# Dense experts replaced by routed experts, begun inside the last attention panel, with indirect transfers on GpSimd

### What is the reference?

```python
def _L1_ffn_ref(x, Wg, bg, bias, W1, b1, W2, b2):
    x_flat = x.reshape(-1, D_MODEL)                      # 4096 x 128
    gate_logits = x_flat @ Wg + bg + bias                # 8 experts
    topk_vals, topk_idx = jax.lax.top_k(gate_logits, TOP_K)      # TOP_K = 2
    topk_w = jax.nn.softmax(topk_vals, axis=-1)
    combine = (jax.nn.one_hot(topk_idx, NUM_EXPERTS, dtype=x.dtype) * topk_w[..., None]).sum(axis=1)
    h = jax.nn.relu(jnp.einsum('td,edh->teh', x_flat, W1) + b1)  # W1: 8 x 128 x 256
    y = jnp.einsum('teh,ehd->ted', h, W2) + b2                   # W2: 8 x 256 x 128
    out = jnp.einsum('ted,te->td', y, combine)
    return out.reshape(x.shape)
...
x = x + _L1_gnn_ref(_layernorm(x, axis=-1), adj, L1_gnn_W, L1_gnn_a)
x = x + _L1_ffn_ref(_layernorm(x, axis=-1)[None], L1_ffn_Wg, ...)[0]
```

### Which lines change?

Only the two chosen experts of a token are computed. While an attention panel of layer 1 runs, the panel two or more before it is normalised, gated, its two experts are chosen and counted, and each token gets a slot in a list of its expert. GpSimd then sends the panel's rows (two f16 parts and a code of the token) to those slots in HBM, 8 indirect transfers of 128 rows a panel. The lists come in two parts: panels 0 to 4, and 5 to 7. Each part is cut in tiles of 128 slots of one expert, with room for partly filled ones: 48 and 32 tiles, 20 groups of 4. SyncE reads the tiles at addresses counted on the chip; TensorE turns them, takes the weights at column offsets held in registers, and multiplies. GpSimd writes each tile of results to its tokens' rows in HBM with an indirect transfer (80 of them), SyncE reads them back in token order, VectorE weighs and adds them, and SyncE and ScalarE's queue store the output. Group 0 begins inside the last attention panel, and the routing of panels 5 to 7 is finished between the groups. GpSimd makes the sends of panels 5 to 7 ahead of its first scatter of results. The attention loops of layer 1 are written out over the panels; those of layer 0 stay loops. Semaphores of finished stages are cleared and used again.

The diff is cut to its core; where removed lines are left out, they are lines of the kernel above.

```diff
+FIRST = PANELS - 3
+PART_PANELS = (range(FIRST), range(FIRST, PANELS))
+PART_TOKENS = tuple(len(r) * PW for r in PART_PANELS)
+PART_TILES = tuple(2 * len(r) * SUB + E for r in PART_PANELS)
...
+SLOT_TILES = sum(PART_TILES)
+ROWS_KEPT = 3
+SLOT_GROUPS = SLOT_TILES // SUB
+GROUPS_FIRST = PART_TILES[0] // SUB
...
+        def choose(dve, v):
+            dve.wait_ge(logits_in, v + 1)
+            t = range(SUB * v, SUB * v + SUB)
+            for k in t:
+                last = nc.vector.max(top8[:, k, :], logits[:, k, :])
+            route_link(last)
+            for k in t:
+                last = nc.vector.max_index(idx8[:, k, :], top8[:, k, :], logits[:, k, :])
+            route_link(last)
+        def count(dve, v):
...
+        def place(dve, v):
+            part = int(v >= FIRST)
+            dve.wait_ge(ranks_in, v + 1)
+            here = next_row_of[:, part]
+            route_link(nc.vector.tensor_tensor(at_row, rank[:, 0:SUB], next_row_of[:, part:part + 1, :]
+                                               .to_broadcast((P, SUB, E)), ALU.add))
+            grown = nc.vector.tensor_tensor(here, here, rank[:, SUB], ALU.add)
...
+        def send(pool, v):
+            pool.wait_ge(placed, v + 1)
+            pool.wait_ge(part_low, v + 1)
+            for n in range(2 * SUB):
+                nc.gpsimd.indirect_dma_start(
+                    out=xs[:, :], out_offset=bass.IndirectOffsetOnAxis(ap=slots[:, v, n:n + 1], axis=0),
+                    in_=xrow[:, v % ROWS_KEPT, n % SUB, :], in_offset=None).then_inc(sent[v % ROWS_KEPT], 16)
...
+            def after_masks(dve, w, j):
+                if j == 1 and w >= 3:
+                    place(dve, w - 3)
+                elif j == 2 and w >= 2:
+                    choose(dve, w - 2)
+                elif j == 3:
+                    finish(dve, w - 1)
+                elif j == 4:
+                    dve.wait_ge(summed_used, w + 1)
+                    panel_stats(dve, w - 1)
+                    panel_moments(dve, w - 1)
+                elif j == 5:
+                    panel_root(dve, w - 1)
+                    if w >= 2:
+                        count(dve, w - 2)
+                elif j == 6 and w == PANELS - 1:
+                    ends.append(tile_table(dve, 0, table_chain[0]))
+                elif j == 7 and w == PANELS - 1:
+                    tile_ends(dve, 0, ends[0])
...
+                def begin_panel(w):
+                    if w >= 3:
+                        pe.wait_ge(acc_out, 4 * w + 2)
+                        ranks(pe, w - 3, lambda a, b: PS[:, 3, a:b])
+                    pe.wait_ge(acc_out, 4 * w + 1)
+                    pe.wait_ge(const_low, 1)
+                    turn_panel(pe, w - 2, 0)
+                def first_visit(w):
+                    for m in range(2):
+                        if m == 1:
+                            pe.wait_ge(logits_in, w - 1)
+                        for s in range(SUB):
+                            lhs = ring[0][m].bitcast(F8).rearrange("p (i s) -> p s i", s=SUB)
+                            last = nc.tensor.matmul(acc(0, m), lhs[:, s, 0:P], V[m][:, s, :], start=(s == 0),
+                                                    stop=False)
...
+                    constants(pool)
+                    for w in range(1, PANELS):
+                        add(w - 1)
+                        if w >= 3:
+                            send(pool, w - 3)
...
+                        norm_factors(pool, w - 1)
+                        if w in (5, 6):
+                            low_of_weights(SUB - 1).then_inc(weights_low, 1)
+                        low_parts(nc.gpsimd, w - 1)
+                    experts.gpsimd(pool)
...
+                def load_rows(part):
+                    base = GROUPS_FIRST * part
+                    for g in range(base, base + PART_TILES[part] // SUB):
+                        _, rows = nc.values_load_multi_w_load_instructions(
+                            row_i[0:1, SUB * g:SUB * g + SUB], engines=(nc.sync.engine,), min_val=0,
+                            max_val=sum(PART_ROWS) - P, skip_runtime_bounds_check_because="counted on the chip")
+                        for s in range(SUB):
+                            sp.dma_start(xsb[:, g, s, :], xs[bass.ds(rows[s], P), :]).then_inc(xs_in[g], 16)
+                def results(part):
+                    sp.wait_ge(y_sent[part], 16 * PART_TILES[part])
+                    whole = ys[0:2 * N, :].rearrange("(p c n) f -> p c (n f)", p=P, c=PANELS)
+                    for c in PART_PANELS[part]:
+                        sp.dma_start(yk[c // SUB][:, c % SUB], whole[:, c, :]).then_inc(y_back[c], 16)
+                pad_experts(sp, 0)
+                for k in range(ROWS_KEPT):
+                    sp.wait_ge(sent[k], 16 * 2 * SUB * len(range(k, FIRST, ROWS_KEPT)))
+                sp.wait_ge(padded, 16 * (2 + E))
+                sp.wait_ge(table_ready, 1)
+                load_rows(0)
+                pad_experts(sp, 1)
+                for k in range(ROWS_KEPT):
+                    sp.wait_ge(sent[k], 16 * 2 * SUB * len(range(k, PANELS, ROWS_KEPT)))
+                sp.wait_ge(table_ready, 2)
+                sp.wait_ge(padded, 16 * (2 + 2 * E))
+                load_rows(1)
+                results(0)
+                results(1)
+                store(sp, 1)
+                sp.wait_ge(stored, 16 * GROUPS * PANELS)
+            def gpsimd(pool):
+                def give_back(g):
+                    pool.wait_ge(ids_ready, g + 1)
+                    pool.wait_ge(y_in, g + 1)
                     for s in range(SUB):
...
+                        nc.gpsimd.indirect_dma_start(
+                            out=ys[:, :], out_offset=bass.IndirectOffsetOnAxis(ap=row_to[:, SUB * g + s:SUB * g + s + 1],
+                                                                               axis=0),
+                            in_=y_rows(g)[:, s, :], in_offset=None).then_inc(y_sent[part_of(g)], 16)
+                for v in PART_PANELS[1]:
+                    send(pool, v)
+                for g in range(SLOT_GROUPS):
+                    give_back(g)
...
+            def turn_rows(pe, g):
+                pe.wait_ge(xs_in[g], 16 * SUB)
+                if g:
+                    pe.wait_ge(T_in, g)
+                into = PS[:, 0, :].bitcast(F16)
+                for part in range(2):
                     for s in range(SUB):
...
+                        last = nc.tensor.transpose(into[:, part * PW + s * P:part * PW + s * P + P],
+                                                   xsb[:, g, s, part * F:part * F + F], ident16)
+                last.then_inc(T_done, 1)
...
+                def hidden(g):
+                    at_col = at_cols[g]
+                    pe.wait_ge(T_in, g + 1)
+                    for b in range(HB):
+                        if g >= 2:
+                            pe.wait_ge(h_low, HB * (g - 2) + b + 1)
+                        bank = 1 + 2 * (g % 2) + b
+                        for s in range(SUB):
+                            for n, (x_part, w_part) in enumerate(PARTS):
+                                last = nc.tensor.matmul(PS[:, bank, s * P:s * P + P],
+                                                        W1_p[:, w_part, bass.ds(at_col[s] + b * P, P)],
+                                                        xT[g % 2][:, x_part, s * P:s * P + P],
+                                                        start=(n == 0), stop=(n == len(PARTS) - 1))
+                        last.then_inc(h_done, 1)
+                def down(g, ahead):
+                    at_col = at_cols[g]
+                    pe.wait_ge(h_low, HB * g + HB)
+                    if g:
+                        pe.wait_ge(y_in, g)
                     for s in range(SUB):
...
+                        if s == 2 and ahead < SLOT_GROUPS:
+                            if ahead == GROUPS_FIRST:
+                                pe.wait_ge(table_ready, 2)
+                            columns_of(ahead)
+                        nc.tensor.matmul(PS[:, 5, s * F:s * F + F],
+                                         hot_t[:, SUB * g + s:SUB * g + s + 1].to_broadcast((P, P)), b2_p,
+                                         start=True, stop=False)
                         for b in range(HB):
                             for n, (h_part, w_part) in enumerate(PARTS):
...
+                                last = nc.tensor.matmul(PS[:, 5, s * F:s * F + F],
+                                                        hid[g % 2][:, h_part, b, s * P:s * P + P],
+                                                        W2_p[:, w_part, bass.ds(at_col[s] + b * P, P)], start=False,
                                                         stop=(b == HB - 1 and n == len(PARTS) - 1))
                     last.then_inc(y_done, 1)
...
+                pe.wait_ge(weights_low, 2)
+                for g in range(SLOT_GROUPS):
+                    if g < 2:
```

(202 more changed lines are left out.)

1007 lines of the change are left out of this document (571 added, 436 removed).

### Where does the old version spend its time?

How to read it: one execution, slowest core, us unless ns; L and a number is a source line. 1 busy time by engine, 2 the same in 40 slices (tenths; PEclk the granted TensorE clock), 3 DMA queues, 4 the chain that set the end, 5 groups by cost and what they waited for, 6 DMA issues and landing times. The chain is left out here.

```text
span 802.9 us, 18853 instructions
## 1 busy us (share of the span) xinstructions
PE 704.3 (88%) x6490; PEld 574.4 (72%) x6490; DVE 662.9 (83%) x1513; ACT 513.5 (64%) x795; POOL 252.8 (31%) x311
## 2 busy tenths in 40 slices
PE   3527899999999988579999999997768899999996
PEld 3426788888888878468888888886655556666664
DVE  4869898989989768898787677779679898989897
ACT  3758877877877634767455545648278556666664
POOL 2324444535533203223022112206003223333332
PEclk9759999999999989799999999999959999999999
DMA  9957798799896000000000000300000001000000
GB/s 158 77 58 54 66 82 76 80 93 80 77 100 56 7 0 1 15 1 15 13 0 13 13 12 1 118 0 0 1 6 1 2 1 27 14 13 13 13 13 15
DMA packets 28801, 27.80 MB, mean 35 GB/s; under 512 B 4240, under 2 KB 24928, under 8 KB 28768
## 3 DMA queue, kind: packets, MB, share of 16 engines
q0 software_dynamic: 18432, 16.79, 24.8%
q1 hardware_dynamic: 10336, 10.61, 5.3%
HBM read 75.46 MB, written 2.26 MB: 97 GB/s over the span
## 5 line engine op out<-in xcount | busy, mean ns | idle before, releaser
L799 PE MATMUL PS<-V,work 128*128 128x258 f16 x4096 | 461.0, 274 | 39.2 <-ACT V L854 31.0
L799 PEld LDWEIGHTS PS<-V,work 128*128 128x128 fp8e4 x4096 | 398.4, 98 | 101.7 <-issue 45.8
L207 ACT ACTIVATE work<-s_row,s_big 128x512 uint8 (+1 forms) x254 | 201.5, 862 | 87.2 <-DVE work L739 86.9
L199 DVE TENSOR_SCALAR work<-s_row,neg_s 128x512 uint8 (+1 forms) x258 | 160.5, 624 | 1.5 <-ACT s_row L508 1.5
L739 DVE TENSOR_TENSOR work<-mask,work 128x512 uint32<-128x512 uint32 x128 | 91.2, 712 | 66.8 <-PE PS L799 56.7
L1113 PEld LDWEIGHTS PS<-mask 128*128 128x128 f16 x1536 | 87.7, 98 | 37.9 <-issue 36.0
L1057 POOL TENSOR_TENSOR mask<-mask 128x512 f16<-128x512 f32 x64 | 69.9, 1092 | 142.3 <-ACT mask L1209 142.3
L1113 PE MATMUL PS<-mask 128*128 128x128 f16 x1536 | 96.4, 219 | 14.2 <-issue 14.2
L900 POOL TENSOR_TENSOR work<-work 128x258 f32<-128x258 f32 x56 | 43.4, 784 | 188.7 <-ACT work L818 188.6
L1099 PE MATMUL PS<-mask 128*128 (+1 forms) x384 | 96.7, 390 | 0.0
L758 DVE TENSOR_TENSOR work<-mask,work 128x512 uint32<-128x512 uint32 x126 | 96.5, 766 | 0.1
(11 more groups left out here) (153 smaller groups left out, 444.4 us busy)
## 6 DMA issues: line engine op xcount, KB each, us to landing
raw<-in_adj POOLq DMA_DIRECT2D x128, 128.0 KB, 6.6
s_row<-s_rows SPq DMA_DIRECT2D x14, 256.0 KB, 3.6
X<-in_x SPq DMA_DIRECT2D x8, 256.0 KB, 5.1
out_x<-X SPq DMA_DIRECT2D x32, 64.0 KB, 1.7
mask<-in_L_ffn_W SPq DMA_DIRECT2D x1, 1024.0 KB, 6.0
mask<-in_L_ffn_W SPq DMA_DIRECT2D x2, 512.0 KB, 7.8
mask<-in_L_ffn_b SPq DMA_DIRECT2D x16, 4.0 KB
work<-in_L_gnn_W SPq DMA_DIRECT2D x2, 64.0 KB, 5.0
```

Of the source, the lines that this page charges most:

```text
L199: last = nc.vector.tensor_scalar(gate8[j % 2][:, :, s], s1_row[:, w % 2, :], neg_s2[:, SUB * j + s:SUB * j + s + 1], float(ONE_BYTE), ALU. ...
L207: last = nc.scalar.activation(gate8[j % 2][:, :, s], s1_row[:, w % 2, :], ACT.Relu, scale=BIG, bias=s2_big[:, SUB * j + s:SUB * j + s + 1])
L799: last = nc.tensor.matmul(acc(ib, m), lhs[:, s, ib * P:ib * P + P], V[m][:, SUB * j + s, :], start=(j == 0 and s == 0), stop=(j == PANELS ...
```

### How long did it take before?

| | |
|---|---|
| time, median of 3 runs | 805.97 us (805.32 to 806.06) |
| time of the profiled execution | 804.55 us |
| its span in the trace | 802.9 us |
| TensorE busy | 704.3 us (88%) |
| VectorE busy | 662.9 us (83%) |
| ScalarE busy | 513.5 us (64%) |
| GpSimd busy | 252.8 us (31%) |
| mean granted TensorE clock | 0.953 of full speed |

### What happened to the run time?

The edit cost 1.9% of the run time.

The changed kernel takes 821.08 us (median of 4 runs, 820.34 to 822.76), against 806.01 us for the kernel before on the same chip. The ratio is 1.0193, with a 95% interval from 1.0179 to 1.0207. It is slower by 15 us, where 76 us less had been forecast.

The account below looks back on a forecast made before the run. Bounds before: TensorE without a gap in the last attention stage, and dense experts with TensorE busy 92 of 100 us. Experts' start 590 + placing 28 + sends and scatters 97 + tail 14 = 729; predicted 730 us, range 698 to 762.

Parts of the forecast that it names:

- Routing inside attention costs about 10 us; the experts start near 590 us.: Last attention stage: some 25 small matmuls a panel and VectorE work add 10 us over six panels, experts starting near 590.
- Computing goes at 3.5 to 4.5 us a group, and the last panel is placed 28 us behind the start.: Routed experts: 20 groups take 70 to 90 us; last panel placed at the seventh group, about 28 us in.
- An indirect transfer costs 1.1 us on GpSimd.: GpSimd's sends and scatters: each estimated at twice a direct transfer's 0.542 us; 8 sends and 80 scatters take 97 us.
- The prediction's slower case: Indirect transfers cost 2.3 us beside busy VectorE, sends delay attention: 202 us behind 620, 836 us with tail; slower, chance 0.04.
- Scatters, not matmuls, set the end.: End of the experts: GpSimd's 8 sends and 80 scatters, 97 us after the last panel's placing, should set the end.
- The tail of 14 us: Behind the last scatter: its landing, three panels of combining (8 us) and the stores (1.7 us to landing), 14 us.

### Why was the prediction wrong: two loads over 127 partitions that had no price, and three terms that were too small?

The main cause of the measured 821.08 us is a stall of about 60 us inside the last attention stage. The change loads the experts' first weights there with two transfers of 127 partitions, 1016 KB each. They run at 24 GB/s and keep the 16 DMA engines busy for a share of 0.07, one engine's share; 2 x 1016 KB at 24 GB/s are 87 us, and the trace shows them from 449 to 539.5 us. The next panel's row of scores is issued behind them on the same queue, and attention stops until it lands at 540.2 us. With both transfers cut into 126 partitions and one, and nothing else changed, the kernel took 762.86 us, which is 5.4% faster than the kernel before instead of 1.9% slower. With both cut by experts, so that each still spans 127 partitions, it took 820.94 us. With one of the two left over 127 partitions it took 780.74 or 784.68 us. The bytes, the broadcast and the number of transfers are thereby ruled out, and the partition count is shown to be the cause. The differences of 18 us and more are far above the 4 us that the runs of one kernel spread over.

The Trainium skill, page "DMA: Bandwidth & Descriptors", section "Why a DMA increments its semaphore by 16 and not by 1", says that a transfer uses the largest number of engines up to 16 that divides the size of the slowest dimension on both sides, so 127 partitions get one engine. By that rule 126 partitions would get 14, which is an estimate from the page. The trace agrees for 127: a DMA share of 0.07 while nothing else moved. For 126 it fits: the share was 0.93, 0.87 and 0.94 in the three stretches of 2 us from 454 to 460 us, with the row of scores and some of GpSimd's transfers among them, and 14 of 16 are 0.875.

Of the two consequences of the late transfers, the row of scores that queues behind them (ScalarE waited 60.0 us for it) and the weights that GpSimd needs before it can go on with the routing (62.0 us), no run takes one away without the other. The trace has both landing within 1 us of each other, at 539.6 and 540.2 us, and then 6.1 us in which ScalarE waits for GpSimd's pass over the late weights. How much either wait alone would cost stays open.

**Routing inside attention costs about 10 us; the experts start near 590 us.** This is the step that failed. The prediction counted engines only, 10 us over six panels. It put at nothing the loads on SyncE's queue, which are part of the change and in the path of every row of scores. The first expert transposes stand at 649.6 us in the kernel as changed and at 592.1 us with both loads cut, so that term alone was 57.5 of the 91 us between the forecast 729 and the span of 819.6.

That 592.1 is so near to 590 is in part luck. With both loads cut, six attention panels took 185.5 us, where the dense kernel's took 170.2: 15 us more and not 10. Some 4 us of these 15 aren't routing: the panel in which GpSimd made its pass over the weights (4.93 us) took 34.9 us and its neighbours 30.2 and 31.0, and a VectorE instruction of 128x4 lasted 4.81 us beside that pass, against 0.17 us at its shortest. This is read from the trace, no run leaves the pass out. Against it, the first transposes of the experts come 27.2 us behind GpSimd's last addition in these panels (564.9 us), since group 0 begins inside the last attention panel; in the dense kernel it was 40.5 us (547.7 to 588.2).

**Computing goes at 3.5 to 4.5 us a group, and the last panel is placed 28 us behind the start.** A group took about 5.1 us, with TensorE busy for 87.5 of 92 us and ScalarE for 55.5, so TensorE and not ScalarE set the groups' pace. The estimate took 56 ns for a matmul of 128x128, and here it was about 90: the first 24 matmuls of a group took 2.2 us and the last 28 about 2.5 us, where 24 of the same shape took 1.34 or 1.50 us in the dense kernel. The weights' address of the 24 comes from a register, and the trace shows 16 register instructions of 46 ns on the queue of the weight loads for each 24 matmuls, 0.74 us, which is about the difference. That is read from the trace and wasn't tried by itself. The last panel's first send came 42.7 us behind the start (649.6 to 692.3) and not 28, which is seven groups at 4 us. Half of these 15 us is the pace, seven groups at 5.06 us. The other half has two parts: the first group's matmuls began 1.75 us behind the start, and the placing stands behind the hidden rows of the eighth group, which began at 686.8 us, 5.5 us ahead of the send.

**An indirect transfer costs 1.1 us on GpSimd.** It cost 0.97 + 0.30 = 1.27 us, and the 88 of them took 112 us instead of 97: 15 us. The prediction's slower case, in which VectorE's work stretches a transfer to 2.3 us and the kernel takes 836 us, isn't what happened: the median is 0.967 us, and that the measured 821 lies near 836 has another cause.

**Scatters, not matmuls, set the end.** This was right. With half of GpSimd's scatters left out of the kernel with cut loads, it took 717.22 us instead of 762.86, and TensorE's last group then set the end.

**The tail of 14 us** behind the last scatter took 15 us (804.5 to 819.6).

The measured sum is 649.6 + 42.7 + 112.2 + 15.1 = 819.6 us, beside the forecast 590 + 28 + 97 + 14 = 729. The gain itself was rightly seen, though too large: with both loads cut the routed experts beat the dense ones by 43 us, where 76 had been forecast. At 762.86 us that kernel is still 33 us over the forecast 730 and just over the upper end of the range of 698 to 762. So the two loads of 127 partitions account for the change being slower, and the sizes of the placing and of the indirect transfers for most of the rest.

### What carries over to other kernels?

Look at the number of partitions of every transfer that a change adds, and not at its bytes alone. Here two loads of 127 partitions took about 43 us each at 24 GB/s, and cut into 126 and one both had landed after 12 us, together with the row of scores behind them. Price what stands on a queue behind a new transfer as well: here a bias of 8 KB and a row of scores of 256 KB were each held up by 40 us and more. When work is spread by indirect transfers, count them, here at 1.27 us each on GpSimd, and see whether that row is longer than the computing that it serves. And look for the instruction that a forecast wait really hangs on: the hidden rows of an eighth group, and the placing behind them, were 5.5 us here.

### What did the runs show of the hardware that was not expected?

- SyncE didn't go on soon after issuing a transfer over 127 partitions: the issue of the next took 40.4 to 43.1 us in four places, whether that was a bias of 8 KB or a load of 256 KB, and 18 to 23 us when the transfer ahead had half the bytes. The issue of the slow transfer itself took 0.25 to 0.27 us.
- In rows of 24, 128x128 matmuls whose weights' address comes from a register took about 92 ns apiece (2.2 us), against 56 to 62 ns with a fixed address in the dense kernel (1.34 to 1.50 us). For three such matmuls there are two register instructions of 46 ns. That these are the reason wasn't tried.
- GpSimd's indirect transfers of 128 rows were 0.97 us at the median and 0.30 us apart, for rows of 516 bytes as for rows of 512. The longest of 144 took 1.49 us, though many ran beside a VectorE busy for 22 of 28 us.
- VectorE was held up beside GpSimd: an instruction of 128x4 on VectorE took 4.81 us while GpSimd made four sums of 128x512 in 4.93 us, 1.68 to 2.15 us in three other panels in which GpSimd worked on the weights, and 0.17 us at its shortest.
